# Three pairs of row scores ahead of the first column product, instead of two, in a fused cross-attention and ternary-FFN kernel

### What is the reference?

```python
def _L0_xattn_ref(query, key, value, mask, Wq, Wk, Wv, Wo):
    Q = (query @ Wq).reshape(b, q_len, G, Hpg, dh) / math.sqrt(dh)
    K = (key @ Wk).reshape(b, kv_len, G, dh)
    V = (value @ Wv).reshape(b, kv_len, G, dh)
    scores = jnp.einsum('bqghd,bkgd->bghqk', Q, K) + m * rel
    scores = jnp.where(mask[:, None, None, None, :], scores, neg)
    w = jax.nn.softmax(scores, axis=-1)
    out = jnp.einsum('bghqk,bkgd->bqghd', w, V)
    return out.reshape(b, q_len, G * Hpg * dh) @ Wo

x = x + _L0_xattn_ref(_layernorm(x), ctx_2048, ctx_2048, mask, Wq, Wk, Wv, Wo)
x = x + _L0_ffn_ref(_layernorm(x), w_gate_up, w_proj)
# ffn: weights quantized to ternary per group of 64, silu(gate) * up, rms_norm, down projection
```

### What was edited?

The first loop computes three pairs of batch 1 in place of two, and the second starts with the fourth pair. A tenth entry exists in `PE_ROWS`, and an eleventh is added for the third turn of the first loop; it asks for nothing that was not asked for before.

```diff
-LEAD = 2
+LEAD = 3
...
-PE_ROWS = [0, 6, 6, 6, 6, 6, 6, 7, 8, 9]
+PE_ROWS = [0, 6, 6, 6, 6, 6, 6, 7, 8, 9, 9]
```

### What did one profiled run look like?

The page is one execution under the profiler, slowest core; times in us unless marked ns, Lnnn a source line. Parts: engine busy times, 40 slices in busy tenths (PEclk is TensorE's granted clock), DMA queues, the critical chain, the costliest instruction groups (busy, mean ns, idle before and its releaser), DMA issues.

```text
span 140.3 us, 2209 instructions; the slowest of 8 cores (135.3 to 140.3 us)
## 1 busy us (share of the span) xinstructions
PE 115.2 (82%) x789; PEld 73.7 (53%) x789; DVE 109.0 (78%) x212; ACT 84.3 (60%) x140; POOL 42.0 (30%) x61
## 2 busy tenths in 40 slices
PE   0056999997878657989989799568999999999980
PEld 0034996875434233322334346237988778877730
DVE  1522925689898786679989499989999999979940
ACT  3046009498899974668585593368998984333200
POOL 6283500202230000044562022481002961642020
PEclk9999999999999995555999999999999999999999
DMA  2999999999968600006999999424003699777003
GB/s 81 254 274 249 221 258 204 178 181 158 192 109 119 110 3 0 0 5 175 263 185 203 210 209 203 77 49 79 0 0 61 106 195 192 138 138 132 5 0 117
DMA packets 8807, 18.70 MB, mean 133 GB/s; under 512 B 902, under 2 KB 1730, under 8 KB 8540
## 3 DMA queue, kind: packets, MB, share of 16 engines
q0 software_dynamic: 7168, 13.03, 54.6%
q1 hardware_dynamic: 1628, 5.53, 12.8%
HBM read 17.14 MB, written 0.41 MB: 125 GB/s over the span
## 4 chain that ended last, share of the span: by engine, by line
PE 61%; ACT 16%; DMA 7%; DVE 7%; issue 3%; POOL 2%; SPq 1%; ACTq 0%
PE ps L1012 16%; PE ps L777 13%; PE ps L1038 10%; DMA wq_s<-in_wq 7%; PE ps L907 7%; PE ps L770 6%; PE ps L893 4%; ACT scales L369 3%; ACT sizes L356 3%; ACT qst L396 2%; ACT wq_s L356 2%; PE ps L869 2%; POOL rstd L299 2%; ACT kst L398 2%; ACT wq_s L369 2%
## 5 line engine op out<-in xcount | busy, mean ns | idle before, releaser
L281 POOL DMA_DIRECT2D w_ffn<-qd x22 | 20.2, 1021 | 61.5 <-DVE qd L500 50.7
L369 ACT ACTIVATE scales<-ps 128x1024 bf16<-128x1024 f32 x18 | 18.4, 1020 | 8.2 <-PE ps L770 8.2
L1012 PE MATMUL ps<-ctx_s,w_ffn 128*128 128x200 f16 x256 | 23.1, 249 | 0.2 <-DVE ctx_s L670 0.2
L1012 PEld LDWEIGHTS ps<-ctx_s,w_ffn 128*128 128x128 bf16 x256 | 22.1, 98 | 2.0 <-issue 0.6
L635 DVE TENSOR_REDUCE mx<-ps 100x2 f32<-100x722 f32 x16 | 14.2, 905 | 5.0 <-PE ps L869 4.8
L356 ACT ACTIVATE sizes<-w_ffn 128x1024 bf16<-128x1024 bf16 x17 | 17.5, 1068 | 0.0
L500 DVE TENSOR_TENSOR qd<-qd,w_ffn 128x1024 bf16<-128x1024 bf16 x24 | 16.3, 679 | 0.1
L492 DVE SCALAR_TENSOR_TENSOR qd<-w_ffn,qd 128x512 uint32<-128x512 uint32 x24 | 16.3, 679 | 0.0
L404 ACT ACTIVATE big<-ps 128x400 f32<-128x400 f32 (+1 forms) x24 | 10.9, 505 | 6.6 <-PE ps L893 6.4
L1038 PE MATMUL ps<-w_ffn,big 128*100 128x512 bf16 x64 | 14.8, 379 | 0.0
L770 PE MATMUL ps<-sizes,block 128*128 128x512 bf16 x36 | 12.5, 434 | 1.8 <-ACT sizes L346 1.5
(11 more groups left out here) (102 smaller groups left out, 190.8 us busy)
## 6 DMA issues: line engine op xcount, KB each, us to landing
w_ffn<-in_w_all POOLq DMA_DIRECT2D x11, 512.0 KB, 14.4
w_ffn<-qd POOLq DMA_DIRECT2D x22, 256.0 KB, 6.6
ctx_s<-in_ctxT SPq DMA_DIRECT2D x2, 722.0 KB, 16.8
ctx_s<-ctx_s POOLq DMA_DIRECT2D x6, 200.0 KB, 3.3
wq_s<-in_wq SPq DMA_DIRECT2D x1, 1024.0 KB, 10.5
wo_s<-in_wo SPq DMA_DIRECT2D x1, 1024.0 KB, 7.2
big<-in_w_all SPq DMA_DIRECT2D x1, 512.0 KB, 7.4
xs<-in_x SPq DMA_DIRECT2D x2, 200.0 KB
```

The lines of the kernel that those rows point to most:

```text
L281: pool.dma_start(w_ffn[:, u, :], qd[:, u % OWN, :], accum_op=ALU.add).then_inc(w_acc[u % OWN], 16)
L369: A(qs[u % RING], ps_scale, ACT.Copy).then_inc(scale_done, 1)
L1012: last = nc.tensor.matmul(ps[:, 2 + m % 3, e * TOK:(e + 1) * TOK], w_ffn[:, gate_unit(m), k * 256 + e * P:k * 256 + (e + 1) * P], z2T[:, h ...
```

### How fast was the old version?

| | us |
|---|---|
| device time, median of 2 runs (142.43 and 142.51) | 142.47 |
| the profiled execution, whole | 142.06 |
| its span on core 3, the slowest | 140.3 |
| busy there: PE / DVE / ACT / POOL | 115.2 / 109.0 / 84.3 / 42.0 |

### What was predicted before the run?

PE and ACT, arriving last before the second reciprocal, were taken to bound the slowest core. 142.06 + 1.35 (order) + 0.4 (clock) = 143.8 us, with the median 0.41 above that execution: 144.2 us, range 142.3 to 145.4.

### Did it help?

Run time went up by 2.1%.

The changed kernel takes **143.93 us** (median of 11 runs), the kernel before 142.32 us (median of 10 runs, among them the two shown ahead, whose median is 142.47). The ratio of the two is 1.0212, with a 95% interval of 1.0138 to 1.0285; it leaves out executions in which the cores of a die ran longer at a lower clock, as some do whatever the kernel. The plain medians differ by 1.6 us or 1.1%. It is slower, and whether by a little less or a little more than 2% is open. The prediction was 144.2 us in a range of 142.3 to 145.4.

What follows compares the result with a forecast made beforehand.

Steps and rivals of the forecast that it cites:

- The ladder: Batch 1's row scores, column products and exponentials: everything on ACT up to exponential 3 comes one rung later, +1.35 us.
- Nothing comes back on DVE: DVE's quantization run starts 0.2 to 0.25 us earlier, but DVE waits that much longer before the second reciprocal: worth nothing.
- The clock: Low clock on the slowest core, 52.4 to 66.0 us: its return decides -0.5 to +1.2 us, taken as +0.4.
- Half of the low time is lost: Dense products with values and ones: 16 take 2.78 us at low clock, 1.48 us otherwise, so about half is lost.
- The longer low clock: Rival: slowest core low one more stretch of 3.4 us and falling before 52.4 us; 145.7 us, over 2% slower, chance 0.18.
- The row scores as the bound: Rival: DVE's quantization run carries the path, so no change; 142.2 to 143.0 us, chance 0.15.
- The kept clock: Rival: denser PE from 50.3 to 51.2 us keeps the slowest core's clock; faster, 140.8 or 139.5 us, chance 0.07.

Runs made afterwards that it cites:

- e2: Changed kernel with 21 matmuls on a zeroed tile in PE's own waits; 147.04 us against 145.60 for e1 on the same chip.
- e1: Kernel before with 16 matmuls on a zeroed tile in PE's waits from batch 1's row scores to the value products; 145.60 us against 145.34.
- e6: Changed kernel with ACT's copy of the sums number 9 moved ahead of exponential 3; 147.78 us, a time said to say nothing.
- e8: Kernel before with column product and sums ahead of each pair, copy 9 ahead of exponential 3, six zeroed-tile matmuls; 141.44 us, said to say nothing.
- e11: Kernel before with e1's 16 zeroed-tile matmuls and 10 more around the second layernorm; 139.09 us against 145.28, ratio 0.964.
- e12: e4's order with sums number 10 ahead of pair 6, 13 zeroed-tile matmuls between row scores and e11's ten; 141.26 us, ratio 0.977 to the kernel before.
- e7: Changed kernel with only e2's last four table entries, 11 zeroed-tile matmuls between product 4 and the exponential run; 142.05 us, said to say nothing.
- e4: Kernel before, two pairs ahead, with the column product ahead of the pair of row scores in each turn; 145.32 us against 145.34.
- e3: Four pairs ahead of the first column product, where the kernel before has two; 151.89 us against 145.34, ratio 1.045.
- e10: Changed kernel unchanged, run again on the third chip; 148.81 us against 145.28 for the kernel before, ratio 0.996.

### Why was the prediction right, and where it was not?

**The ladder, +1.35 us: right in its steps and nearly in its size.** Set against core 1's clock, the single exponentials, the copies of the sums (55.52 and 57.32 for 55.6 and 57.4), the run of six (59.28 for 59.4) and the last copy of maxima (57.62 for 57.65) came within 0.12 us of the forecast. It is 1.21 us in the changed kernel, 1.30 with fillers. e2 against e1 shows it at full clock, e6 shows its link.

**Nothing comes back on DVE: right, with the wait in another place.** DVE started its long run 0.28 us earlier and waited the more. Ahead of the second reciprocal it waited 2.07 us, not the 2.6 named. On the filled kernel another 0.41 us stand ahead of the first reciprocal, 2.48 together.

**The clock, +0.4 us in bounds of -0.5 and +1.2: the sum held, the picture behind it did not.** I thought of it as the length of a stretch that one core has anyway, and named the span of an undisturbed core after the change, 137.35 us. There was no such core; the two shortest spans, 137.4 and 137.5 us, are near it by accident, each with a low stretch in it. That seven of eight cores did not fall before I even counted against the rival. The change brought every core down, seven of them at a place that I had seen as two gaps of PE and not priced: 9 to 12 us after the mark. Four of the eight have the second reciprocal 2.65 to 2.8 us later after the mark than the undisturbed cores before, 1.3 by order and the rest by one low stretch. The slowest lost much less: 30.33 us after the mark on core 7 now, 30.21 on core 3 before. Windows of core 7 (as above):

```profile
50.00:54.00 4.00, 2.77 (x12) 0.85 0.00 0
54.00:58.00 4.00, 2.94 (x11) 0.73 0.00 0
58.00:62.00 4.00, 2.83 (x9) 0.70 0.00 0
```

It falls near 52 us and is back after 66, as named, but with 3.4 us at full clock between. By the mean clocks, 0.964 now and 0.951 before, its low time is 10.1 us where core 3 had 13.7. At 1.48 us for 3.4 that is about 1.6 us less lost (an estimate), as much as the order cost. The metric sees only the slowest core, and so the sum came out, in part by luck: 1.6 us between the medians, less the 1.3 of the order, is 0.3 for the clock. That split of the slowest core is a subtraction, not shown by a run. In the profiled pair the slowest cores differ by 0.5 us alone, which would put the clock term at -0.8, outside its bound; one execution each can't carry that.

**Half of the low time is lost: a little too much.** 1.48 us for 3.4 is 0.43, the 1.62 of e8 0.47.

**The rivals.** The longer low clock did not come about as a median in the first comparison, though the interval of the ratio (1.0138 to 1.0285) holds the place where it was put, 145.7 over 142.47 or 1.023; more cores low, its premise, was right. The row scores as the bound had no part here, but e8 shows them close behind. The kept clock was wrong in its sign: no core kept its clock with the denser 0.9 us, and the waits behind it brought the fall. The Trainium skill, "TensorE: Matmul & The Clock Gate", section "Part 1: The HAM clock gate", has sustained activity lift the throttle. The fillers agree with that: with them, no core of e1, e2, e11 or e12 was at 0.50 here.

### What carries over to other kernels?

When you move work ahead of something in an in-order list, follow what is released by the thing that is pushed back, around the loop through the other engines, until it comes to the same list again: here one pair of 0.31 us became 1.3 us, because a copy of sums stands behind the fourth exponential and releases the next sums. Read the granted clock on every core, not only on the slowest: before, the slowest of eight had a low stretch and set the time, and the kernel with cheap matmuls in PE's waits (26 of them) was 3.6% faster on one chip, part of it because the FFN kept its clock there, where the order is worth 1.3 us or 0.9%. Put such fillers only where PE would wait in any case, and never ahead of the instruction that another engine waits for. When a change to an order gains nothing, look for the second bound: here it stood 0.4 us behind the first.

### What did the runs show of the hardware?

- A core's TensorE went to 0.50 in low stretches of 3.4 us, or 6.8, 10.2, 13.7 and 17.1, within 0.1 us. After waits of 1.12 and 0.73 us with about 1.1 us of work between (core 0 of the changed kernel) it fell 2 to 3 us later; where the waits held fillers it did not (e7).
- What a low stretch of 3.4 us costs depends on what it falls on. On the products with the values it was 1.48 to 1.62 us. About 2.5 us after the mark, among the row scores, it was 0.65 us in e7 (reciprocal at 28.21 and 28.22 in place of 27.56) and 1.22 us in e4 (27.13 for 25.91).
- In the dense FFN the granted clock of some cores is 0.81, from about 100 us to the end, and they take nearly 7 us longer (93.3 and 86.6 us from the mark in e1, at the same place up to then). It came in pairs of neighbouring cores: in the profiles cores 2 to 5 (e1), all eight (e2), 4 to 7 (e3), 0 to 3 (e4), 6 and 7 (e10). The pairs change from one execution to the next: by spans, in e1's other five, 6 and 7; 4 and 5; 2 to 7; 0 to 5; 2, 3, 6 and 7. In e11 it came in none of six executions. The Trainium skill, "TensorE: Matmul & The Clock Gate", section "Part 1: The HAM clock gate", tells of a limit of 13/16 (0.8125) for a whole die once three of its cores run dense matmuls. The level agrees. That it comes with three dense cores does not agree with e11, where all eight were in the dense FFN at 1.00, nor the whole die with e1's cores 2 to 5 and e10's 6 and 7, as a die has four cores. What decides it is open.
- The medians of one kernel differ between sets of runs by more than the change: 142.32, 145.34 and 145.28 us for the kernel before, the last two on two different chips. There, 10 of 11 and 15 of 17 executions had cores of over 142 us.
